# Mixture-of-experts stage: results scattered by token and choice and read back in 4 KB runs, together with a re-ordered routing stage

**Trace summary.** One profiled execution on the slowest core, in us unless ns is written; L12 is line 12 of the kernel. 1 busy time (PEld: TensorE's weight loads), 2 busy tenths in 40 slices (PEclk: granted clock), 3 DMA queues, 4 the chain that ended last, 5 costly groups with the idle time before them and its releaser, 6 DMA issues. The chain is left out here.

```text
span 1645.1 us, 26256 instructions
## 1 busy us (share of the span) xinstructions
PE 1489.9 (91%) x9136; PEld 1322.7 (80%) x9136; DVE 961.0 (58%) x1619; ACT 768.6 (47%) x2008; POOL 154.1 (9%) x138
## 2 busy tenths in 40 slices
PE   7999969999999999999999999999977588889951
PEld 5888868999999999899999899999965468888840
DVE  5322247666767666667666677666655647666421
ACT  3211135555656555556555456555543116777500
POOL 0000000000000000000000000000005313333254
PEclk9999989999999999999999999999997789999975
DMA  7555542111312111322111231121004016876587
GB/s 238 146 167 167 141 179 91 65 39 51 116 66 77 65 39 51 104 78 71 55 55 45 79 109 65 46 71 38 14 1 145 0 64 206 280 258 225 178 141 149
DMA packets 101242, 171.58 MB, mean 104 GB/s; under 512 B 10310, under 2 KB 45162, under 8 KB 97054
## 3 DMA queue, kind: packets, MB, share of 16 engines
q1 hardware_dynamic: 91518, 153.55, 28.3%
q0 software_dynamic: 9632, 16.80, 5.2%
HBM read 128.36 MB, written 49.81 MB: 108 GB/s over the span
## 5 line engine op out<-in xcount | busy, mean ns | idle before, releaser
L84 PE MATMUL ps_q<-xt,wq_hi 128*128 128x256 f32 x1024 | 302.9, 296 | 11.1 <-DMA xt<-x_scratch 11.1
L86 PE MATMUL ps_q<-xt,wq_hi 128*128 128x256 f32 x1024 | 292.2, 285 | 0.0
L85 PE MATMUL ps_q<-xt,wq_lo 128*128 128x256 f32 x1024 | 292.0, 285 | 0.0
L656 ACT ACTIVATE s_sb<-s_sb,nmax 128x128 f32<-128x128 f32 x512 | 199.7, 391 | 130.4 <-DVE nmax L734 130.4
L732 DVE TENSOR_TENSOR s_sb<-ps_s,s_cross 128x512 f32<-128x512 f32 x128 | 88.6, 692 | 241.4 <-ACT s_cross L645 241.4
L84 PEld LDWEIGHTS ps_q<-xt,wq_hi 128*128 128x128 f32 x1024 | 199.2, 195 | 11.7 <-DMA xt<-x_scratch 11.5
L645 ACT ACTIVATE s_cross<-ps_s 128x512 f32<-128x512 f32 x128 | 76.4, 597 | 278.1 <-PE ps_s L809 278.1
L84 PE MATMUL ps_y<-wo_hi,o_hi 128*128 128x512 f32 x512 | 202.9, 396 | 0.9 <-DVE y L712 0.9
L86 PE MATMUL ps_y<-wo_lo,o_hi 128*128 128x512 f32 x512 | 203.3, 397 | 0.0
L85 PE MATMUL ps_y<-wo_hi,o_lo 128*128 128x512 f32 x512 | 203.2, 397 | 0.0
L85 PEld LDWEIGHTS ps_q<-xt,wq_lo 128*128 128x128 f32 x1024 | 199.4, 195 | 0.0
(11 more groups left out here) (239 smaller groups left out, 3206.4 us busy)
## 6 DMA issues: line engine op xcount, KB each, us to landing
xt<-x_scratch SPq DMA_DIRECT2D x32, 1024.0 KB, 4.9
w_raw<-in_L_ffn_ew SPq DMA_DIRECT2D x93, 256.0 KB
slots_y<-y_out SPq DMA_DIRECT2D x31, 512.0 KB
v_full<-v_out SPq DMA_DIRECT2D x64, 128.0 KB, 2.5
k_full<-k_out SPq DMA_DIRECT2D x16, 512.0 KB, 2.8
w_raw<-in_L_xattn_Wq SPq DMA_DIRECT2D x16, 512.0 KB, 4.2
kt_raw<-k_full SPq DMA_DIRECT2D x32, 256.0 KB, 2.7
vt_raw<-v_full SPq DMA_DIRECT2D x32, 256.0 KB, 2.7
```

What stands on the lines that cost most here:

```text
L84: pe.matmul(out, w_hi, x_hi, start=first, stop=False)
L85: pe.matmul(out, w_lo, x_hi, start=False, stop=False)
L86: return pe.matmul(out, w_hi, x_lo, start=False, stop=last)
L656: last = act.activation(s_sb[:, i], s_sb[:, i], ACT.Exp, bias=nmax[:, i:i + 1], accum_out=sums[:, i:i + 1])
```

**Timings so far.**

| what | value |
|---|---|
| median of 3 runs | 1645.01 us |
| the profiled execution's own time | 1646.91 us |
| its span in the profile | 1645.1 us |
| TensorE busy, share of the span | 91% |
| VectorE, ScalarE, GpSimd busy | 58%, 47%, 9% |
| stage three, from its first instruction to the end | 400.2 us |
| one-hot columns times gates on GpSimd (L1328), each of 2 | 4.49 us |
| one tile of `y` plus the shared expert on VectorE (L967), each | 0.746 us |

**Reference program.**

```python
T, E, K, INTER, DIM = 2048, 16, 2, 128, 512
scores = softmax(xt @ router_w + router_b) + router_bias
# two of four groups are kept, then the two best experts of those
_, idx = top_k(masked, K)
gate = zeros((T, E)).at[arange(T)[:, None], idx].add(take_along_axis(scores, idx, 1))
for e in range(E):                       # a scan in the reference
    h = silu(xt @ w1[e] + b1[e]) * (xt @ w2[e] + b2[e])
    y = y + gate[:, e:e+1] * (h @ w3[e] + b3[e])
z = silu(xt @ sw1 + sb1) * (xt @ sw2 + sb2) @ sw3 + sb3
x = x + tanh(g_ffn) * (y + z)
```

**Patch.**

- The results are no longer stored in slot order. Each slot's two halves are scattered by an indirect DMA of GpSimd to row 2 x token + choice of the table (`slot_row`; `slot_token` is `slot_row` shifted right by one). The 32 adding gathers are gone; SyncE reads each tile's 128 pairs as runs of 4 KB, and VectorE adds the two rows to `y`.
- Logits are formed with the tokens as the stationary side, tile by tile; the turning of them and the `fold` matrix are gone.
- The one-hot matrices are built wholly on VectorE, in four quarters, and multiplied as they come.
- All four up-projections of `shared[0]` are issued ahead of the one-hot products, with ScalarE copying the gate half out of PSUM for the first two. Its last down-projection runs behind the first transposes of slot 0.
- The gates' transposes for the bias product (`stacked`, `b3`) move into slots 0 and 1, and the product itself to `shared[1]`.
- Expert weights are loaded once `experts_made` is reached, without a wait for the slot tables.

```diff
-            sp.wait_ge(slots_found, 2)
-            over_slots(sp, slot)
-            for s in range(SLOTS - 4, SLOTS):
-                store(s, s % 2)
+            over_slots(sp, load_w)
+            sp.wait_ge(y_scattered[0], 32 * (SLOTS - SLOTS // 2))
+            sp.wait_ge(y_scattered[1], 32 * (SLOTS // 2))
+            for o in range(OCTETS):
+                for n in range(4 * o, 4 * o + 4):
+                    sp.dma_start(y2_pairs[n], choices_v[n]).then_inc(y2_in[o], 16)
...
-            for o in range(OCTETS):
-                for i in range(2):
-                    if i:
-                        pool.wait_ge(combined[o], 64)
-                    for n in range(4 * o, 4 * o + 4):
-                        pool.indirect_dma_start(
-                            out=y[:, n, :], out_offset=None, in_=scratch["slots_y"],
-                            in_offset=bass.IndirectOffsetOnAxis(ap=moe["rows"][:, i, n:n + 1], axis=0),
-                            compute_op=ALU.add).then_inc(combined[o], 16)
+            def scatter(s):
+                pool.wait_ge(y_out_made, 2 * s + 2)
+                for half in range(2):
+                    pool.indirect_dma_start(
+                        out=choices_y, out_offset=bass.IndirectOffsetOnAxis(
+                            ap=moe["slot_row"][:, 2 * s + half:2 * s + half + 1], axis=0),
+                        in_=y_out[s % 2][:, half], in_offset=None,
+                        bounds_check=2 * T - 1, oob_is_err=False).then_inc(y_scattered[s % 2], 16)
...
+            for s in range(2):
+                gather(s)
+            pool.wait_ge(slots_made, 2)
+            for s in range(2, SLOTS + 4):
+                if s < SLOTS:
+                    gather(s)
+                if s >= 4:
+                    scatter(s - 4)
...
# ScalarE, evacuate(s, r)
-                        act.wait_ge(y_stored[r], 8 * (s - r))
+                        act.wait_ge(y_scattered[r], 16 * (s - r))
...
# ScalarE and VectorE, slots 0 and 1 (their gates_high / gates_low)
+                if isinstance(s, int) and s < 2:
+                    gates_high(2 * s)
+                    gates_high(2 * s + 1)
...
# VectorE, one-hot matrices
+            for q in range(4):
+                i, tiles = q // 2, slice(8 * (q % 2), 8 * (q % 2) + 8)
+                row_of, col_of = hot_row[q % 2], hot_col[q % 2]
+                if q >= 2:
+                    dve.wait_ge(hot_used, q - 1)
+                dve.tensor_tensor(row_of[:], along(lanes[:], 8), spread(lane[:, i, tiles], P), ALU.is_equal)
+                link(dve.tensor_tensor(col_of[:, :, 0], along(columns[:], 8), spread(column[:, i, tiles], COLS),
+                                       ALU.is_equal))
+                link(dve.tensor_tensor(col_of[:, :, 1], col_of[:, :, 0], spread(choice_gates[:, i, tiles], COLS),
+                                       ALU.mult))
+                dve.tensor_tensor(col_of[:, :, 0], col_of[:, :, 0], spread(token_numbers[:, i, tiles], COLS),
+                                  ALU.mult).then_inc(hot_made, 1)
...
# VectorE, the end
-                shared[1].dve_add(dve, o, gain, combined)
+                dve.wait_ge(y2_in[o], 64)
+                for i in range(2):
+                    for g in range(4):
+                        n = 4 * o + g
+                        if i:
+                            dve.wait_ge(y2_added, 8 * o + g + 1)
+                        else:
+                            dve.wait_ge(shared[0].y_added, TILES)
+                        dve.tensor_tensor(y[:, n], y[:, n], y2_pairs[n][:, i], ALU.add).then_inc(y2_added, 1)
+                dve.wait_ge(y2_added, 8 * o + 8)
+                shared[1].dve_add(dve, o, gain)
...
# TensorE
+            def tile_logits(n):
+                pe.wait_ge(x_lo_made, n + 1)
+                if n == 0:
+                    pe.wait_ge(small_lo_made, 1)
+                tokens = slice(n * P, n * P + P)
+                for c in range(C):
+                    pe.matmul(ps_l[:, n].rearrange("p s e -> p (s e)"), x_hi[:, c, tokens],
+                              rw[:, c].rearrange("p s e -> p (s e)"), start=c == 0, stop=False)
+                    last = pe.matmul(ps_l[:, n, 0], x_lo[:, c, tokens], rw[:, c, 0], start=False, stop=c == C - 1)
+                return last
...
+            shared[0].pe_up(pe, 2, True)
+            shared[0].pe_up(pe, 3, True)
+            for q in range(4):
+                pe.wait_ge(hot_made, q + 1)
+                for n in range(8):
+                    last = pe.matmul(ps_slots, hot_row[q % 2][:, n], hot_col[q % 2][:, n].rearrange("p k s -> p (k s)"),
+                                     start=q == 0 and n == 0, stop=q == 3 and n == 7)
+                last.then_inc(hot_used, 1)
...
-            for o in range(OCTETS):
-                shared[0].pe_down(pe, o, (stacked, b3))
-                if o + 2 < OCTETS:
-                    shared[0].pe_up(pe, o + 2)
+            for o in range(3):
+                shared[0].pe_down(pe, o)
...
-            pe.wait_ge(shared[0].h_made, OCTETS)
-            pe.wait_ge(shared[0].y_added, TILES)
+            pe.wait_ge(shared[0].h_made, 3)
             turn(0, 0)
+            shared[0].pe_down(pe, 3)
             over_slots(pe, slot)
```

More of the change, by code:

```diff
@@ L934, in act_job, with act_gate, act_h_high @@
                        bias=self.moe["shared_bias"][:, 0, self.half:self.half + 1]).then_inc(self.silu_made, 1)
+    def act_gate(self, act, o):
+        r = o % 2
+        act.activation(self.h_sb[r][:], self.ps_up[2 * r + 1][:], ACT.Identity,
+                       bias=self.moe["shared_bias"][:, 1, self.half:self.half + 1]).then_inc(self.gate_copied, 1)
+    def act_h_high(self, act, o):
+        r = o % 2
         act.wait_ge(self.h_made, o + 1)
@@ L939, in act_job @@
         act.activation(self.h_hi[r][:], self.h_sb[r][:], ACT.Copy).then_inc(self.h_hi_made, 1)
+    def act_job(self, act, o):
+        self.act_silu(act, o)
+        self.act_h_high(act, o)
     def dve_split(self, dve, raw):
@@ L943, in dve_split, with dve_h_copied @@
         dve.tensor_tensor(self.w_lo[:], raw[:], f32(self.w_hi[:]), ALU.subtract).then_inc(self.w_lo_made, 1)
+    def dve_h_copied(self, dve, o):
+        r = o % 2
+        dve.wait_ge(self.silu_made, o + 1)
+        dve.wait_ge(self.gate_copied, o + 1)
+        dve.tensor_tensor(self.h_sb[r][:], self.silu[r][:], self.h_sb[r][:], ALU.mult).then_inc(self.h_made, 1)
+        dve.wait_ge(self.h_hi_made, o + 1)
+        dve.tensor_tensor(self.h_lo[r][:], self.h_sb[r][:], f32(self.h_hi[r][:]),
+                          ALU.subtract).then_inc(self.h_lo_made, 1)
     def dve_h(self, dve, o):
@@ L963, in dve_add, with pe_up @@
             n = 4 * o + i
-            if combined is not None:
-                dve.wait_ge(combined[o], 128)
             dve.scalar_tensor_tensor(out=self.y[:, n, :], in0=self.ps_down[i][:], scalar=gain[:],
                                      in1=self.y[:, n, :], op0=ALU.mult, op1=ALU.add).then_inc(self.y_added, 1)
-    def pe_up(self, pe, o):
+    def pe_up(self, pe, o, copied=False):
         r = o % 2
@@ L973, in pe_up @@
             pe.wait_ge(self.w_lo_made, 1)
-        if o >= 2:
+        if copied:
+            if o >= 2:
+                pe.wait_ge(self.gate_copied, o - 1)
+        elif o >= 2:
             pe.wait_ge(self.h_made, o - 1)
@@ L1014, in stage_three @@
     COLS = 2 * SLOTS
-    NOWHERE = 2 * T
+    NOWHERE = 4 * T
     RING = 8
@@ L1030, in stage_three @@
             "slot_token": b.sb("slot_token", [P, COLS], mybir.dt.uint32),
+            "slot_row": b.sb("slot_row", [P, COLS], mybir.dt.uint32),
             "slot_gate": b.sb("slot_gate", [P, COLS]),
-            "rows": b.sb("rows", [P, 2, TILES], mybir.dt.uint32),
         }
+        b3 = b.sb("b3", [3 * 32, D], F32R)
         work = [[b.sb(f"s_{name}{i}", [P, 512], dt) for i in range(2)]
@@ L1036, in stage_three @@
         weights = [(b.sb(f"sw_hi{half}", [P, 3, 512], F32R), b.sb(f"sw_lo{half}", [P, 3, 512], F32R))
-                   for half in range(2)]
+                   for half in (1,)]
+        with ExitStack() as first_half:
+            e = Buffers(nc, first_half)
+            weights.insert(0, (e.sb("sw_hi0", [P, 3, 512], F32R), e.sb("sw_lo0", [P, 3, 512], F32R)))
+        stacked = b.sb("stacked", [3 * 32, T], F32R)
+        y_out = [b.sb("y_out1", [P, 2, D])]
+        w_raw = [b.sb(f"w3_raw{i}", [P, 3, 512]) for i in range(2)]
+        rows_in = [b.sb(f"rows_in{i}", [P, 2, D]) for i in range(2)]
         with ExitStack() as early:
@@ L1042, in stage_three @@
             sw_raw = [e.sb(f"sw_raw{half}", [P, 3, 512]) for half in range(2)]
-            logits_t = e.sb("logits_t", [2 * E, 2, 512])
         with ExitStack() as middle:
             e = Buffers(nc, middle)
-            hot_row = [e.sb(f"hot_row{i}", [P, TILES, P]) for i in range(2)]
-            hot_col = [e.sb(f"hot_col{i}", [P, TILES, 2, COLS]) for i in range(2)]
```

(189 more changed lines are left out.)

112 lines of the change are left out of this document (31 added, 81 removed).

**Effect.** The edit saved 2.8% of the run time.

The changed kernel takes 1596.66 us (median; 1595.53 to 1598.2) against 1643.95 us of the kernel before, run beside it: a ratio of 0.9716 with a 95% interval of 0.9697 to 0.9735, 47.3 us less.

The account below looks back on a forecast made before the run. The prediction took VectorE's adds to set the ending and VectorE's adds and splits the stretch before the slots, GpSimd not setting the slots' pace. 1645 - 33 - 31 + 8 = 1589 us; it predicted 1588 us, 1565 to 1612.

Parts of the forecast that it names:

- 33 us off the ending: Tail after the last slot's result: GpSimd's 32 adding gathers go, 93.8 us become about 61 us, 33 us less.
- 31 us off the time ahead of the slots: Stage three ahead of the slots: GpSimd's columns wait shortened, up-projections and a down-projection moved; slot 0 starts 31 us sooner.
- 8 us added in the slots: Slots: the moved gates' work, the last down-projection and a fuller DMA cost about 8 us.
- some 14 us to the first four tiles: Ending: last scatter, two issues near 1.05 us and some 4 us to land, then four tiles in about 8 us.
- 40 us of VectorE and its gaps: Ending: 32 adds at 0.69 us, 16 at 0.75 us, two h at 1.4 us, 37 us, with 3 us of gaps.
- 5 us for the last store: End of the kernel: the last store takes 5 us after VectorE's work.
- The wait for GpSimd's columns: Ahead of the slots: this wait becomes some 12 us of VectorE work with products running beside it, about 8 us less.
- A fuller DMA: Slots: fuller DMA was one of three items costing about 8 us together.
- The way to a slower kernel: Slots: 124 software-issued scatters and gathers at 2.5 us take 310 us, not 189.60; about 1700 us; chance of slower 0.04.

**Why the prediction was nearly right in the sum and wrong in its terms.**

The forecast was 1588 us; 1596.66 us was measured. It had three terms: 33 us off the ending, 31 us off the time ahead of the slots, 8 us added in the slots. The profiles give 42.8, 18.4 and 13.7.

**The main cause of the gain is the ending**, as forecast. With the old ending put back alone the kernel took 1641.6 us, against 1596.7 us as changed and 1643.2 us before: 45 us of the 47. In the old ending GpSimd issued 32 adding gathers of 1.54 us with 0.3 us between, and each second choice waited for the first to land; 93.8 us passed from the last result to the end while VectorE was busy for 16.5 us. In the new one it is 51.0 us with VectorE busy for 35.8 us. What pays first is that the adds left the DMA, and with them the wait of each second choice for the first: plain gathers with VectorE's adds, no scatter and no order by token, took 1609.5 us. Which of the two pays more no run shows. Scattering into a table ordered by token and reading it tile by tile brought 13 us more. The 4 KB runs brought nothing: with 2 KB runs the kernel took 1594.1 us.

**The ending was priced 10 us too long.** The forecast had some 14 us to the first four tiles, 40 us of VectorE and its gaps, and 5 us for the last store. These make 59 us, not the 61 that it put down, so 2 us of the 10 are in the sum. Measured: 13.2 us, 34.5 us and 3.3 us. The term that was mis-sized is VectorE's: eight adds take 4.9 us in a row, 0.61 us each, where the rows' mean of 0.69 us for one was summed. Neighbouring instructions overlap in the trace, so the start-to-start distance is the price of a row of them. The 13.2 us are in part luck: the reads were priced at the 242 GB/s of the slots and ran at 413 in the median slice, yet the first four tiles landed 8.4 us after the first read was issued, where 8 us were forecast; and VectorE came free of the shared expert's h only then.

**"Slot 0 should start 31 us sooner" failed: it was 18.4 us.** This counts up to the shared expert's last down-projection, as the forecast did, which put that one into the slots; slot 0's own first up-projection product starts 13.1 us sooner. The sum counted the one-hot matrices, the up-projections moved ahead and VectorE's chain, and left out the first item of the stage, the logits formed tile by tile. They took 45.1 us in place of 33.5 before. With the old form put back the kernel took 1584.25 us, and the first silu of slot 0 came 13.5 us earlier after the start of the stage (97.4 us in place of 110.9): 18.4 + 13.5 is 31.9 us, about the forecast. The other parts of that term were sized well: from the end of the routing to the last one-hot product 16.4 us in place of 22.6 (6.2 less, where 8 was forecast), and from there to the shared expert's last down-projection 20.7 us in place of 44.4 (23.7 less, where 23 was left over for it). The wait for GpSimd's columns that was to go was uneven: the two gate products shown at 4.49 us took 7.13 and 1.85 us. The sign of what was left out stood in the diff: 128 products, each with a weight load of 128 columns, in place of 32 products 512 wide and the turning of their results. It stood in the trace before as well, where four products of 32 columns start 0.21 to 0.23 us apart near 1301 us, at the low clock; 128 at 0.21 us are 27 us.

**The slots' 8 us became 13.7 us, all of it ahead of the fourth slot's silu.** From there to the last silu both kernels take 161 us. Of the 13.7 us, 5.3 are the shared expert's last down-projection with slot 0's second transposes, work that stood ahead of the cut before and that the forecast had in this term. The other 8.4 us lie between slot 0's first up-projection product and the fourth silu, and go with the moved gates' work: with it left out the kernel took 1588.5 us, 8.2 us less, and 7.8 us less lay between the first silu and the fourth, as TensorE no longer waited 6.25 us for the gates and no longer ran 6.2 us at half the clock behind that wait. A part of the 5.3 us is the clock of the execution: from the last down-projection to the first silu the changed kernel took 8.4 us at a granted clock of 0.80, and two versions that differ from it elsewhere, one reading runs of 2 KB and one without the gates' work, 6.8 and 6.9 us. "A fuller DMA" did not come true: padding rows are no longer written, and the busy share of DMA in the later slots fell from 0.73 to 0.63.

**The way to a slower kernel** that the forecast named, GpSimd falling behind with four indirect DMAs a slot, did not happen: plain gathers and scatters held GpSimd for 1.1 to 1.2 us an issue, with 0.3 us between, not the 2.5 us that the adding gathers with their waits came to. But it was near, with some 148 of 161 us taken.

Put together: -42.8, -18.4 and +13.7 make -47.5 us, and the medians differ by 47.3 us. That the sum came within 9 us is in part luck: the ending was 9.8 us better than its term, the start of the slots 12.6 and the slots 5.7 us worse.

**What to carry to other kernels.**

Look at what adds. An indirect DMA that adds, four in flight and each second one waiting for the first, left VectorE idle for most of the ending; letting the DMA only move and VectorE only add, without that wait, took off 32 us, and scattering results as they are made, while the issuing engine had idle time, 13 us more. Judge such a reordering by the wait that ends last: once VectorE's adds set the pace, longer DMA runs are worth nothing. And price every hunk of a large diff that stands on the chain: one that swaps wide products for many narrow ones, each with its own weight load, cost 12.4 us here, a fifth of the 59.7 us that the rest gained.

**What the runs showed of the hardware.**

- **TensorE's clock stayed low while the engine was busy.** Over the 45.1 us in which the changed kernel forms its logits TensorE was busy for 40.37 us, and the granted clock was 0.51 of full speed, that is 1.2 GHz; with the logits formed by products 512 wide it was 0.79 in a stretch of 32.2 us, TensorE busy for 24.92 us. In the changed kernel it rose to 2.4 GHz among the up-projections with their 512-wide products, which follow the logits:

```profile
1286.10:1289.20 3.10, 3.10 (x8) 2.47 (x9) 2.29 (x6) 1.06 (x3) 0.00 (x0) 0.50 0.00 0
1289.20:1300.00 10.80, 10.65 (x49) 8.40 (x48) 10.01 (x27) 3.07 (x5) 0.00 (x0) 1.00 0.00 0
```

  The Trainium skill, "TensorE: Matmul & The Clock Gate", section "What's actually happening", says that the gate follows how busy the engine has been of late. Taken as busy by the profile's columns this trace does not bear that out: TensorE was 90% busy over the narrow products, at half speed for nearly all of them.
- **An indirect DMA's hold on GpSimd depends on its kind.** A plain gather of 128 rows of 2 KB took 1.05 to 1.13 us in the mean of a kernel (most near 1.0 us, single ones up to 2.0), a scatter 0.97 to 1.36 us, an adding gather 1.54 us, and some 0.3 us lie between two that wait for nothing.
- **Scattered rows that fall outside the table cost no transfer.** Of 7936 slot rows 3840 are padding; with the scatter the whole kernel moved 163.76 MB in place of 171.58 MB, and 3840 rows of 2 KB are 7.86 MB.
